# A graph-attention layer on eight cores: two passes over 512 rows become one pass over 1024

## The chip, the cores and the metric

The kernel runs on all 8 cores of one Trainium2 chip. Each core works alone on its own 1024 of the 8192 rows, and nothing is exchanged between cores. The time is the device time of the slowest core in microseconds (us). The engines of a core are named as in the profile: PE (TensorE, matmul), PEld (its weight load), DVE (VectorE), ACT (ScalarE), POOL (GpSimd), SP (SyncE, which here only issues DMAs).

## The reference

```python
Wh = h @ W_w.T                      # h is x, 8192 x 128
si = Wh @ a1
sj = Wh @ a2
e = si[:, None] + sj[None, :]
e = jnp.where(e >= 0, e, NEG_SLOPE * e)          # slope 0.2
e_masked = jnp.where(adj == 0, FILL_VAL, e)      # adj 8192 x 8192, int32
alpha = jax.nn.softmax(e_masked, axis=1)
agg = alpha @ Wh                                  # rows without an edge: 0
elu = jnp.where(agg > 0, agg, jnp.expm1(agg))
return _layer_norm(h + elu, gamma, beta)
```

## The kernel before

A core holds all of x (64 tiles of 128 columns of the adjacency, `x_sb`, each 128 numbers wide plus a 129th column) and streams its share of the transposed adjacency, 32 MB, through 20 buffers of 512 KB (`adj_sb`).

The exponentials are split so that no score matrix is ever exponentiated. Per column, the kernel makes a score, its gap to the largest score over all columns, and two factors, `q_cols` and `g_cols`. Per row it makes one number p. The weight of row i and column j is then min(max(p, g), adjacency bits): one SCALAR_TENSOR_TENSOR on DVE (line 471), in which the integer adjacency, read as bits, is 0 or a mask. The factor q goes into x: every x tile is multiplied by its q, and q itself fills the 129th column, so that one matmul gives both the numerator and the denominator of the softmax. W is applied afterwards to the 128-wide sums.

The stages, in order:

- **Scores.** x arrives in 11 groups (five of 8 tiles, then six of 4; line 232 issues them). DVE makes the scores of 48 tiles (line 554), POOL multiplies groups 1 and 4 of 8 tiles each (line 629) and ACT adds those up (line 418). DVE reduces to the maximum (lines 561, 563) with one PE matmul in between (line 337).
- **Entry.** ACT makes `rise` of the first 512 rows (line 367), q (424), g (425) and p of these rows (372), then copies q into the 129th columns (429). DVE scales the first 6 x tiles (571), POOL 18 tiles in three goes (608), ACT the other 40 one by one (360).
- **Two passes** of 512 rows. In a pass a step v takes one buffer, that is two x tiles by 512 rows: DVE makes two 512-wide weight instructions into one of 10 weight slots, PE does 8 matmuls (2 tiles, 4 blocks of 128 rows, line 259), one PSUM bank for each block. A matmul of float32 shows as two records in the trace, so 512 matmuls are 1024 records. The last step of pass 0 and the last two of pass 1 go block by block, so that block sums are finished one after the other.
- **Tail of pass 0**, spread over the steps of pass 1: ACT copies the sums out (377), PE transposes them (303), ACT copies (384), PE projects with W (312), ACT makes exp and relu (394, 400), DVE inverts the denominators (483, 486), adds (499, 508), takes statistics (515, 521, 526), POOL raises to the power -1/2 (615), DVE centres and scales (531, 541), SP stores (227).
- **Tail of pass 1**, behind its matmuls, in two parts of 2 blocks (`PARTS` 1 and 2). DVE inverts for both parts ahead of everything else, and copies the transposed sums of part 2 itself (492).

SP issues the loads in program order: a, w, all of x, adjacency 0 to 18, the three small tables of the tail (w_t, gamma, beta), then the rest. From buffer 20 on, a load waits until DVE has used what lies in its buffer.

## Time and profile before

| | |
|---|---|
| median of 3 runs | 157.03 us (156.47 to 157.44) |
| the profiled execution's own time | 156.67 us |
| its span, first to last instruction (slowest core, 2) | 154.9 us |
| spans of the eight cores | 152.9 to 154.9 us |
| mean granted TensorE clock of the cores | 0.932 to 0.943 |
| busy: PE 127.6, PEld 124.1, DVE 113.1, ACT 30.4, POOL 13.1 us | 82, 80, 73, 20, 8% of the span |
| DMA | 38.75 MB, mean 250 GB/s |

The span lies 1.8 us below the execution's own time. All rows below are of core 2 unless a group says otherwise. Starts are counted from the start of the span. In the chain of waits, a piece ends where the next one begins; in the timeline, a length runs to the end of an instruction, and neighbours on one engine overlap a little.

### The profile page before, as it was taken

Reading aid. Unit: us, or ns where it says so; the run is one execution under the profiler, and the core shown is the slowest. Engines: PE = TensorE matmul, PEld = TensorE weight load, DVE = VectorE, ACT = ScalarE, POOL = GpSimd, SP = SyncE. Lnnn points to the kernel's source line nnn. Section 1 sums busy time; section 2 is a strip of 40 time slices with the busy share of each in tenths; the row PEclk is TensorE's granted clock in tenths of the full one; section 3 lists DMA queues with packets and bytes.
Section 4 is the critical chain, followed back from the end, with each engine's and each line's share of the span. In section 5 each row is a group of like instructions: output and inputs, shape, how many; then the busy total and the mean of one; then the engine's idle time right before and its main releaser. Section 6 shows DMA issues by size and latency. Waiting matters only on the chain.

```text
span 154.9 us, 2766 instructions; the slowest of 8 cores (152.9 to 154.9 us)
## 1 busy us (share of the span) xinstructions
PE 127.6 (82%) x1070; PEld 124.1 (80%) x1070; DVE 113.1 (73%) x276; ACT 30.4 (20%) x107; POOL 13.1 (8%) x16
## 2 busy tenths in 40 slices
PE   0383003999999999999999999999999999999910
PEld 0260002999999999999999999999999999999710
DVE  0089996999999338897896499989999993000294
ACT  3156417999000000000000101005000000000430
POOL 2042504800000000000000000000002000000021
PEclk9999555589999999999999999999999999999995
DMA  2999999999998999999999999999999730000002
GB/s 34 210 301 317 287 358 335 339 353 332 343 344 187 220 338 331 347 304 320 356 325 353 329 293 318 336 352 352 321 326 308 277 91 0 4 0 0 0 0 68
DMA packets 12605, 38.75 MB, mean 250 GB/s; under 512 B 1456, under 2 KB 2992, under 8 KB 12592
## 3 DMA queue, kind: packets, MB, share of 16 engines
q1 hardware_dynamic: 12592, 38.57, 77.7%
q8 instruction: 8, 0.13, 0.4%
q14 instruction: 5, 0.04, 0.1%
HBM read 38.04 MB, written 0.52 MB: 249 GB/s over the span
## 4 chain that ended last, share of the span: by engine, by line
PE 78%; DVE 13%; DMA 4%; issue 1%; ACT 1%; SPq 1%; DVEq 0%; ACTq 0%
PE acc L259 76%; DVE wgt L554 9%; DMA x_sb<-x_tiles 4%; PE p_ps L303 1%; DVE work L541 1%; PE p_ps L312 1%; DVE stats L515 1%; DVE agg L508 1%; DVE work L499 1%; PE acc L337 1%; DVE wgt L471 0%; ACT xt_own L367 0%; DVE x_sb L571 0%; DVE work L531 0%; DVE s_cols L554 0%
## 5 line engine op out<-in xcount | busy, mean ns | idle before, releaser
L259 PE MATMUL acc<-x_sb,wgt 128*128 128x129 f32 x1024 | 117.9, 278 | 2.0 <-DVE wgt L471 1.9
L259 PEld LDWEIGHTS acc<-x_sb,wgt 128*128 128x128 f32 x1024 | 117.3, 195 | 2.4 <-ACT x_sb L429 2.2
L471 DVE SCALAR_TENSOR_TENSOR wgt<-p_ps,g_cols,adj_sb 128x512 f32<-128x512 f32 x128 | 86.8, 743 | 8.9 <-PE acc L259 5.2
L554 DVE CUSTOM_DVE_ANT_0 wgt<-x_sb,work 128x128 f32<-128x128 f32 x48 | 14.2, 363 | 8.5 <-DMA x_sb<-x_tiles 8.5
L377 ACT COPY sums<-acc 128x258 f32<-128x258 f32 x4 | 1.5, 374 | 85.1 <-PE acc L259 85.1
L483 DVE TENSOR_SCALAR den<-sums 128x2 f32<-128x2 f32 (+1 forms) x3 | 0.5, 170 | 20.0 <-ACT sums L377 20.0
L615 POOL TENSOR_TENSOR rstd<-var_eps,minus_half 128x2 f32<-128x2 f32 (+1 forms) x3 | 2.6, 860 | 118.9 <-DVE var_eps L526 118.9
L360 ACT ACTIVATE x_sb<-x_sb,q_cols 128x128 f32<-128x128 f32 x40 | 11.8, 386 | 0.0
L337 PEld LDWEIGHTS acc<-ident,top 128*128 128x128 f32 x2 | 0.5, 310 | 11.0 <-DVE top L561 11.0
L337 PE MATMUL acc<-ident,top 128*128 128x128 f32 x2 | 0.8, 502 | 10.2 <-DVE top L561 10.2
L608 POOL TENSOR_TENSOR x_sb<-x_sb,q_cols 128x768 f32<-128x768 f32 x3 | 5.1, 1722 | 7.8 <-ACT q_cols L424 7.8
L418 ACT ACTIVATE wgt<-wgt 128x128 f32<-128x128 f32 x16 | 4.7, 295 | 4.1 <-POOL wgt L629 4.1
L629 POOL TENSOR_TENSOR wgt<-x_sb,work 128x1024 f32<-128x1024 f32 x2 | 4.5, 2243 | 11.3 <-DMA x_sb<-x_tiles 11.3
L327 PE MATMUL acc<-ident,x_sb 128*128 128x128 f32 x8 | 2.0, 428 | 2.9 <-DMA x_sb<-x_tiles 2.9
L318 PE MATMUL acc<-w_sb,a_sb 128*128 128x128 f32 x2 | 0.8, 500 | 4.3 <-DMA w_sb<-w 4.3
L327 PEld LDWEIGHTS acc<-ident,x_sb 128*128 128x128 f32 x8 | 1.6, 224 | 3.2 <-DMA x_sb<-x_tiles 3.2
L318 PEld LDWEIGHTS acc<-w_sb,a_sb 128*128 128x128 f32 x2 | 0.5, 310 | 4.3 <-DMA w_sb<-w 4.3
L554 DVE DVE_READ_ACCUMULATOR2_ANT s_cols<- 128x1 f32 x48 | 3.7, 77 | 0.0
L418 ACT ACTIVATION_READ_ACCUMULATOR wgt<-wgt 128x1 f32 x16 | 3.0, 186 | 0.0
L394 ACT ACTIVATE work<-p_ps,rden 128x128 f32<-128x128 f32 x4 | 1.1, 367 | 9.2 <-PE p_ps L312 9.2
L333 PE MATMUL si_ps<-xt_own,work 128*128 128x512 f32 x4 | 2.6, 791 | 0.0
L384 ACT COPY xt_own<-p_ps 128x512 f32<-128x512 f32 (+1 forms) x2 | 1.0, 479 | 8.2 <-PE p_ps L303 8.2
(45 smaller groups left out, 35.9 us busy)
## 6 DMA issues: line engine op xcount, KB each, us to landing
adj_sb<-adj_t SPq DMA_DIRECT2D x64, 512.0 KB, 18.7
x_sb<-x_tiles SPq DMA_DIRECT2D x5, 516.0 KB, 9.0
x_sb<-x_tiles SPq DMA_DIRECT2D x6, 258.0 KB, 11.8
out<-work SPq DMA_DIRECT2D x1, 256.0 KB, 2.6
out<-work SPq DMA_DIRECT2D x2, 128.0 KB, 1.8
w_sb<-w SPq DMA_DIRECT2D x1, 64.0 KB, 3.1
wt_sb<-w_t SPq DMA_DIRECT2D x1, 64.0 KB, 17.5
gamma_sb<-gamma SPq DMA_DIRECT2D x1, 64.0 KB, 18.2
```

Source lines behind the costliest of these rows:

```text
L259: return nc.tensor.matmul(acc[:, b, 0:DB], weights_of(v)[:, h, b * P:(b + 1) * P], x_sb[:, v % PT * PAIR + h, :], start=v == PT and h == 0 ...
L303: mm = nc.tensor.transpose(blocks_of(k, turn_ps[k])[:, b - b0, :], sums[:, b, 0:D], ident[:, :])
L327: mm = nc.tensor.transpose(own_ps[g][:, b * P:(b + 1) * P], x_sb[:, g * GB + b, 0:D], ident[:, :])
L333: nc.tensor.matmul(si_ps[:, g, :], v1_wide, xt_own[:, g * GI:(g + 1) * GI], start=True, stop=True).then_inc(si_done, 1)
L337: nc.tensor.matmul(max_ps, top[:, 0:1].broadcast_to([P, P]), ident[:, :], start=True, stop=True).then_inc(max_done, 1)
L360: nc.scalar.activation(x_sb[:, t, 0:D], x_sb[:, t, 0:D], ACT.Copy, scale=q_cols[:, t:t + 1]).then_inc(t_act, 1)
L418: ins = nc.scalar.activation(pool_products[i][:, k, :], pool_products[i][:, k, :], ACT.Copy, accum_out=s_cols[:, n * XB + k:n * XB + k + 1])
L471: ins = nc.vector.scalar_tensor_tensor(out=weights_of(v)[:, h, :], in0=p_ps[:, g, :], scalar=g_cols[:, t:t + 1], in1=adj_sb[:, v % BUFS, h ...
L554: ins = nc.vector.tensor_tensor_reduce(slot[:, k, :], x_sb[:, first + k, 0:D], v2_row, 1.0, 0.0, ALU.mult, ALU.add, s_cols[:, first + k:fi ...
L608: nc.gpsimd.tensor_tensor(x_sb[:, first:end, 0:D], x_sb[:, first:end, 0:D], q_wide, ALU.mult).then_inc(t_pool, 1)
L615: nc.gpsimd.tensor_tensor(rstd[:, b0:b1], var_eps[:, b0:b1], minus_half[:, b0:b1], ALU.pow).then_inc(rstd_ready, 1)
L629: nc.gpsimd.tensor_tensor(pool_products[i], x_sb[:, n * XB:(n + 1) * XB, 0:D], v2_wide, ALU.mult).then_inc(xv_pool, 1)
```

## The change

One pass over all 1024 rows takes the place of the two passes.

- A step now takes one x tile by 1024 rows. DVE makes one 1024-wide weight instruction for a step (63 of them; tile 0 is made as two halves of 512, each with a semaphore of its own). There are 12 weight slots of one tile. PE does 8 matmuls a step as before, now 1 tile by 8 blocks.
- `acc` holds two blocks in each of 4 PSUM banks: the even block in columns 0 to 128, the odd block in columns 129 to 257. p of all rows is written over `si_ps`, which takes two banks.
- The last eight tiles go block by block: 8 matmuls finish a block.
- The tail has four parts of 2 blocks. PE puts the transposes and projections of parts 0 to 2 between the last blocks and behind them, and those of part 3 at the end. ACT takes all the transposed sums. DVE goes through the parts one after the other.
- All 64 x tiles are scaled by ACT. The first 8 go to a separate table, `own_scaled`, which leaves x as it was for the residual (`x_res` goes away, and the -1 moves into the add of the relu part). DVE and POOL scale nothing.
- p is made for all rows at the entry: `rise` of the first half on ACT and of the second half on DVE, both exponentials on ACT, then q.
- x comes in 10 groups (4, 4, six of 8, 4, 4 tiles), each contiguous in HBM. POOL takes groups 3 and 5.
- The three small tables are loaded behind adjacency 23 (was 18).

```diff
-PASSES = 2
-GI = ROWS // PASSES
-GB = GI // P
-PAIR = 2
-ENDS = (1, 2)
-WGT_SLOTS = 10
-PARTS = [(0, 0, GB), (1, 0, GB // 2), (1, GB // 2, GB)]
+BUFS = 20
+SLOTS = 12
+ENDS = 8
+GROUPS = [(0, 4), (4, 4), (8, 8), (16, 8), (24, 8), (32, 8), (40, 8), (48, 8), (56, 4), (60, 4)]
+POOL_GROUPS = (3, 5)
+LOADS = [f"x{n}" for n in range(len(GROUPS))]
+LOADS += [f"a{t}" for t in range(24)] + ["tail"] + [f"a{t}" for t in range(24, NT)]
+PARTS = [(0, 2), (2, 4), (4, 6), (6, 8)]
...
+        def acc_of(b):
+            return acc[:, b // 2, b % 2 * DB:(b % 2 + 1) * DB]
+        def table_of(t):
+            return own_scaled[:, t, :] if t < OWN else x_sb[:, t, :]
...
+            def product(t, b):
+                return nc.tensor.matmul(acc_of(b), wgt[:, t % SLOTS, b * P:(b + 1) * P], table_of(t), start=False,
+                                        stop=t == NT - 1, skip_group_check=True)
+            def tile(t):
+                if t > 0:
+                    pe.wait_ge(e_ready, t + 1)
+                pe.wait_ge(scaled, t + 1)
+                for b in range(OWN):
+                    if t == 0 and b % (OWN // 2) == 0:
+                        pe.wait_ge(half_ready, b // (OWN // 2) + 1)
+                    mm = product(t, b)
+                mm.then_inc(used, 1)
+            def end_block(b):
+                for t in range(NT - ENDS, NT):
+                    mm = product(t, b)
+                mm.then_inc(block_done, 1)
...
+            column_max()
+            clear()
+            for t in range(NT - ENDS):
+                tile(t)
+            pe.wait_ge(e_ready, NT)
+            pe.wait_ge(scaled, NT)
+            for b in range(OWN):
+                end_block(b)
+                if b >= 2:
+                    (turn, project)[b % 2](b // 2 - 1)
+            turn(3)
+            project(3)
...
+            def factors():
+                act.wait_ge(top_ready, 1)
+                act.wait_ge(si_done, 2)
+                rise_half(0)
+                act.wait_ge(gap_ready, 1)
+                nc.scalar.activation(g_cols[:, :], gap[:, :], ACT.Exp, scale=1.0 - SLOPE).then_inc(g_ready, 1)
+                p_half(0)
+                p_half(1)
+                nc.scalar.activation(q_cols[:, :], gap[:, :], ACT.Exp, scale=SLOPE).then_inc(q_ready, 1)
+            def join():
+                act.wait_ge(q_ready, 1)
+                nc.scalar.copy(own_scaled[:, :, D:DB], ...).then_inc(q_joined, 1)
+                nc.scalar.copy(x_sb[:, OWN:NT, D:DB], ...).then_inc(q_joined, 1)
...
+            take_sums(0)
+            for k in range(len(PARTS)):
+                take_turned(k)
+                if k + 1 < len(PARTS):
+                    take_sums(k + 1)
                 exponential(k)
                 positive(k)
...
+            def tile(t):
+                if t >= SLOTS:
+                    dve.wait_ge(used, t - SLOTS + 1)
+                dve.wait_ge(adj_loaded[t % BUFS], 16 * (t // BUFS + 1))
+                weights(t, slice(0, ROWS)).then_inc(e_ready, 1)
...
+            for k in range(len(PARTS)):
+                invert(k)
+                if k > 0:
+                    scale(k - 1)
+                for step in (add_exponential, add_positive, statistics, moments, variance, centre):
+                    step(k)
+            scale(len(PARTS) - 1)
```

At the entry, ACT's queue before, from the end of the score sums to the x tiles that it scales (`xt_own` here is `rise`, `p_ps` is p):

```order
7 L367 ACTIVATE xt_own<-si_ps,top 128x512
8 L424 ACTIVATE q_cols<-gap 128x64
9 L425 ACTIVATE g_cols<-gap 128x64
10 L372 ACTIVATE p_ps<-xt_own 128x512
11 L429 COPY x_sb<-q_cols 128x64
12 L360 ACTIVATE x_sb<-x_sb,q_cols 128x128 x40
```

The same place of ACT's queue in the changed kernel (`agg` is `rise`, `si_ps` is p):

```order
6 L302 ACTIVATE agg<-si_ps,top 128x512
7 L317 ACTIVATE g_cols<-gap 128x64
8 L308 ACTIVATE si_ps<-agg 128x512 x2
9 L320 ACTIVATE q_cols<-gap 128x64
10 L325 COPY own_scaled<-q_cols 128x8
11 L327 COPY x_sb<-q_cols 128x56
12 L333 ACTIVATE own_scaled<-x_sb,q_cols 128x128 x8
```

q went from ahead of the first exponential of p to behind the second, and the scaling of tile 0, which DVE did before, stands behind q on ACT.

At the end of the program, DVE's queue before, from the last weight instructions on (`den`, `rden`: the inversion; `xt_own<-p_ps`: the copy of the transposed sums):

```order
118 L471 SCALAR_TENSOR_TENSOR wgt<-p_ps,g_cols,adj_sb 128x512 x6
119 L483 TENSOR_SCALAR den<-sums 128x2
120 L486 RECIPROCAL rden<-den 128x2
121 L483 TENSOR_SCALAR den<-sums 128x2
122 L486 RECIPROCAL rden<-den 128x2
123 L492 COPY xt_own<-p_ps 128x256
124 L499 SCALAR_TENSOR_TENSOR work<-work,x_res 128x256
125 L508 TENSOR_TENSOR agg<-agg,work 128x256
```

DVE's queue in the changed kernel, from part 2 of the tail to the first step of the last part:

```order
123 L454 SCALAR_TENSOR_TENSOR work<-work,x_sb 128x256
124 L463 SCALAR_TENSOR_TENSOR agg<-agg,work 128x256
125 L471 BN_STATS stats<-agg 128x6 x2
126 L477 BN_AGGR mean_var<-stats 128x2 x2
127 L482 TENSOR_SCALAR var_eps<-mean_var 128x2
128 L488 SCALAR_TENSOR_TENSOR work<-agg,mean_var,gamma_sb 128x128 x2
129 L445 TENSOR_SCALAR den<-sums 128x2
130 L448 RECIPROCAL rden<-den 128x2
131 L498 SCALAR_TENSOR_TENSOR work<-work,rstd,beta_sb 128x128 x2
132 L454 SCALAR_TENSOR_TENSOR work<-work,x_sb 128x256
```

The inversion of the last part stood ahead of the adds of the part before it, and now stands behind that part's adds, statistics and centring.

ACT's queue at the end of the changed kernel, parts 2 and 3 (`xt_own<-misc_ps` and `xt_own<-acc`: the copies of the transposed sums; `work`: exp; `agg`: relu):

```order
23 L357 COPY xt_own<-misc_ps 128x256
24 L350 COPY sums<-acc 128x258
25 L365 ACTIVATE work<-col_ps,rden 128x128 x2
26 L371 ACTIVATE agg<-col_ps,rden 128x128 x2
27 L357 COPY xt_own<-acc 128x256
28 L365 ACTIVATE work<-acc,rden 128x128 x2
29 L371 ACTIVATE agg<-acc,rden 128x128 x2
```

The copy of the last transposed sums, which DVE made before, stands on ACT behind the four activations of part 2.

## Rows read from the trace of the kernel before

**Rows 1.** The page's part 5: line, engine, operation | busy, mean ns | idle before

```profile
L259 PE MATMUL acc<-x_sb,wgt 128*128 128x129 f32 x1024 | 117.9, 278 | 2.0 <-DVE wgt L471 1.9
L471 DVE SCALAR_TENSOR_TENSOR wgt<-p_ps,g_cols,adj_sb 128x512 f32<-128x512 f32 x128 | 86.8, 743 | 8.9 <-PE acc L259 5.2
L554 DVE CUSTOM_DVE_ANT_0 wgt<-x_sb,work 128x128 f32<-128x128 f32 x48 | 14.2, 363 | 8.5 <-DMA x_sb<-x_tiles 8.5
```

**Rows 2.** The page's part 2: PE's granted clock in 40 slices of 3.87 us

```profile
PEclk9999555589999999999999999999999999999995
```

**Rows 3.** The chain that ended last: start us, us, what (x: records)

```profile
26.91 60.37 PE acc L259 x516
...
87.30 6.96 PE acc L259 x60
...
103.64 0.89 PE p_ps L312 x8
104.53 40.21 PE acc L259 x360
144.74 0.22 PE p_ps L303 x2
```

**Rows 4.** The same chain on core 5, the matmuls of pass 0

```profile
26.77 59.21 PE acc L259 x516
```

**Rows 5.** Timeline of the scores: start us, us, engine, line, operation

```profile
15.15 2.32 POOL L629 TENSOR_TENSOR wgt<-x_sb,work 128x1024 f32<-128x1024 f32 x1 [3.05 <-DMA x_sb<-x_tiles]
...
15.37 2.25 DVE L554 CUSTOM_DVE_ANT_0 wgt<-x_sb,work 128x128 f32<-128x128 f32 x1
```

**Rows 6.** Busy time by window: PE, PEld, DVE, ACT, POOL, PEclk, DMA share, GB/s

```profile
12.00:16.00 4.00, 0.91 (x3) 0.08 (x1) 4.00 (x33) 2.45 (x16) 0.95 (x2) 0.88 0.96 311
...
26.00:30.00 4.00, 3.08 (x14) 3.12 (x15) 4.00 (x7) 3.97 (x15) 4.00 (x3) 0.50 1.03 347
```

**Rows 7.** Timeline of the entry, from the whole maximum to the first scaled tiles

```profile
23.94 0.29 DVE L563 TENSOR_REDUCE top<-acc 128x1 f32<-128x128 f32 x1 [0.89 <-PE acc L337]
...
24.33 0.69 ACT L367 ACTIVATE xt_own<-si_ps,top 128x512 f32<-128x512 f32 x1 [4.38 <-DVE top L563]
...
25.21 0.59 ACT L372 ACTIVATE p_ps<-xt_own 128x512 f32<-128x512 f32 x1
...
25.73 0.29 ACT L429 COPY x_sb<-q_cols 128x64 f32<-128x64 f32 x1
26.05 11.80 ACT L360 ACTIVATE x_sb<-x_sb,q_cols 128x128 f32<-128x128 f32 x40
```

**Rows 8.** Timeline of DVE behind the small tables, steps 19 to 21

```profile
56.55 4.17 DVE L471 SCALAR_TENSOR_TENSOR wgt<-p_ps,g_cols,adj_sb 128x512 f32<-128x512 f32 x6 [4.66 <-PE acc L259]
```

**Rows 9.** Timeline of the last 9 us, one row for each kind of step

```profile
146.33 0.63 ACT L394 ACTIVATE work<-si_ps,rden 128x128 f32<-128x128 f32 x2
146.50 0.17 DVE L486 RECIPROCAL rden<-den 128x2 f32<-128x2 f32 x1
...
146.85 0.63 ACT L400 ACTIVATE agg<-si_ps,rden 128x128 f32<-128x128 f32 x2
...
147.27 0.71 PE L312 MATMUL si_ps<-wt_sb,xt_own 128*128 128x128 f32 x4 [0.52 <-DVE xt_own L492]
147.65 0.42 DVE L508 TENSOR_TENSOR agg<-agg,work 128x256 f32<-128x256 f32 x1
148.02 0.62 ACT L394 ACTIVATE work<-si_ps,rden 128x128 f32<-128x128 f32 x2 [0.54 <-PE si_ps L312]
...
148.85 0.17 DVE L526 TENSOR_SCALAR var_eps<-mean_var 128x2 f32<-128x2 f32 x1
...
151.12 0.74 POOL L615 TENSOR_TENSOR rstd<-var_eps,minus_half 128x2 f32<-128x2 f32 x1 [1.20 <-DVE var_eps L526]
151.48 0.61 DVE L531 SCALAR_TENSOR_TENSOR work<-agg,mean_var,gamma_sb 128x128 f32<-128x128 f32 x2
...
152.00 0.61 DVE L541 SCALAR_TENSOR_TENSOR work<-work,rstd,beta_sb 128x128 f32<-128x128 f32 x2
```

530 lines of the change are left out of this document (205 added, 325 removed).

## The prediction

> **What bounds the kernel now.** I read three views in this order: the costliest groups, the chain that ended last, the timeline at both ends. PE works 117.9 us of 154.9 in the matmuls of line 259 and sits idle 2 us in front of them; DVE needs 86.8 us for the weights and waits in between [rows 1]. The chain says the same: one stretch of matmuls from 26.91 on, broken only by small transposes and projections [rows 3]. So the time is three pieces laid end to end: about 26.9 us until the first matmul, a stream of 1024 records, and 9 us behind the last one.
>
> In the stream, 360 records take 40.21 us, 0.1117 us each [rows 3]. All 1024 at this pace are 114.4 us. The first 516 take 60.37 instead of 57.64 [rows 3]: 2.7 us are lost because the stream starts at the lower clock level, 1.2 GHz, to which the clock fell in slice 5 of the 40 (15.5 to 19.4 us), when PE had little to do, and from which it returns in slice 9 (31.0 to 34.9 us) [rows 2]. Core 5 loses 59.21 - 57.64 = 1.6 us [rows 4]. The 60 records at the change of passes take 6.96 instead of 6.70 us [rows 3]. Transposes and projections inside the stream cost 0.44 (pass 0; half of it, for two blocks, is the 0.22 shown), 0.89 and 0.22 us [rows 3]. The last big matmul ends at 144.74 + 0.22 + 8 x 0.1117 = 145.85; call this point L. The tail behind it is 154.9 - 145.85 = 9.05 us.
>
> **Term 1, the scores: +0.1 us.** The maximum waits for DVE's 48 scores, 14.2 us busy in all [rows 1]. Two of them are stretched to 2.25 us, because POOL multiplies 8 tiles at that moment [rows 5]. The change still gives POOL 16 tiles and DVE 48. The stretch that matters is POOL's second: it starts at 15.15, when tiles 32 to 39 have landed [rows 5]. These same tiles are POOL's second group in the changed kernel, they arrive behind the same bytes, and behind them the same 24 tiles are left to DVE. What is different is what DVE still owes at 15.15. Before, nothing: it stood at tile 31. Now POOL's first go lies at tiles 16 to 23, which land about 11.5, so DVE starts on tiles 24 to 31 near 13.7 and at 0.21 us a tile owes one or two at 15.15: 0.1 to 0.4 us. The first group of 4 tiles instead of 8 lands over a microsecond earlier, but DVE then only waits for the next ones. If contiguous groups load faster, this term is negative (a rival, below). I take +0.1, range -1.0 to +0.4.
>
> **Term 2, the entry: +0.4 us.** Before, from the end of the maximum (23.94 + 0.29 = 24.23) to the first matmul (26.91) it takes 2.7 us. Now ACT's queue sets it. `rise` runs as before, 24.33 to 25.02, and g hides behind it. The two exponentials of p start 25.08 and, at the 0.52 us from start to start which the row of p and the copy behind it show (25.21 to 25.73) [rows 7], 25.60; q starts at 26.12 and takes a quarter of a microsecond; the two small copies behind it run 26.40 to 26.82 (0.29 for the last); then tile 0 is scaled, 0.39 us with the wait: 27.25. The first matmul starts near 27.3, 0.4 later. DVE has its first half of weights by 26.5 and the second by 27.15, so it isn't what PE waits for. Bounds: 0.2 if ACT's short steps overlap more, 0.6 if every wait between them costs 0.1. Behind this, ACT scales 64 tiles at 11.80 / 40 = 0.3 us each [rows 7], against 1.79 us or more for PE per step: hidden.
>
> **Term 3, the stream: -0.3 us.** The same 512 matmuls of the same shape: 114.4 us, and 2.7 us for the clock, which is drawn anew (1.6 to 2.7 between cores 5 and 2 [rows 3, 4]); for the slowest core I keep 2.7. Inside the stream lie three transposes and two projections of two blocks each, 3 x 0.22 + 2 x 0.45 = 1.56 us, against 1.55 before. The 0.26 us at the change of passes go.
>
> What has to stay hidden: the weights. Two 512-wide instructions a step cost 2 x 0.69 us [rows 8] (4.17 us for six, with 0.74 for the last to end); one 1024-wide instruction lies between half of a fixed part less and the same, 1.1 to 1.4 us. PE takes 16 x 0.1117 = 1.79. Either is cover enough, so the gain on DVE, 5 to 15 us in all, is worth nothing. Loads: the small tables hold up the adjacency by some 4.7 us, and step 19 gets its weights at 57.9 [rows 8] when PE reaches it at 26.91 + 2.7 + 19 x 1.79 = 63.6: 5.7 us to spare. (The row names PE as releaser, but PE was done with the slot long before; it was the load.) Five loads later, at 1.6 us each, this becomes 64.5 + 1.3 against 27.3 + 2.7 + 24 x 1.79 = 73: 7 us to spare. The last eight tiles need all weights when PE ends step 55, near 130; step 63 needs its slot from step 51, done near 123, and 1.3 us more.
>
> **Term 4, the tail: +1.3 us.** The last block ends at L as before; only two blocks (part 3) are then unprojected, as before. But part 2 ends with L now, not 1.1 us sooner, and the queues are ordered otherwise:
> - Projection of part 2 until L + 0.45; ACT's exp starts L + 0.48 (146.33 before, the same distance), relu ends L + 1.63 (146.85 + 0.63) [rows 9].
> - DVE: second add from L + 1.70, variance done 1.37 later (147.65 to 148.85 + 0.17) [rows 9]: L + 3.07. Centring of two blocks, then the inversion of part 3, two steps of 0.17: L + 3.9.
> - Only then may ACT start exp of part 3. Its data are there sooner: the copy of the transposed sums stands on ACT behind relu of part 2 and ends L + 1.97, the projection 0.75 later. So exp would start L + 2.75 by the data, and starts L + 3.95 by the inversion; before, 148.02 = L + 2.17 [rows 9].
> - Relu ends 1.15 later (L + 5.10), DVE's second add from L + 5.16, variance L + 6.53, POOL's power 0.08 + 0.74, gap 0.14, scaling 0.61: L + 8.10. The store and the end take 154.9 - 152.61 = 2.29 [rows 9]: L + 10.4.
>
> 10.4 against 9.05: +1.3, range +0.9 to +1.6.
>
> **Sum.** 0.1 + 0.4 - 0.3 + 1.3 = +1.5 us. The span becomes 156.4, its execution 158.2, and against the median of the runs, 0.36 us above that execution, 157.03 + 1.5 = 158.5 us. Its own range is 157.7 to 159.3.
>
> **The rivals.**
>
> *Faster loads of x.* Between 12 and 16 us x comes at 311 GB/s, the adjacency later at 347 [rows 6]. If contiguous groups reached that, 4.2 MB would be through 1.4 us sooner, and tiles 32 to 39 about 0.9; DVE, never far ahead, would follow. For it: the DMA share is 0.96 there, so the engines are busy and not fast. Against: a partition's run is 4 KB or 2 KB long before and after, only its neighbours in HBM move. Time: 158.5 - 1.0 = 157.5.
>
> *The shared banks.* The odd blocks' sums start at column 129 of a bank. No row shows a matmul that writes there; in the rows before, each block starts a bank. The nearest rows for a price are the pace in one bank for 8 records in a row, which costs nothing extra, and the slowest stretch at full clock, 6.96 / 60 = 0.116 against 0.1117 [rows 3]. If the 512 records of odd blocks cost 0.0043 us more each, it is 2.2 us, and the time 160.7, clearly slower. It decides from any extra that DVE and DMA don't hide, since PE has no slack at all. The Trainium skill, page "SBUF — State Buffer", section on the DMA port swizzle, says of PSUM that it has 8-byte lines of two fp32 values and that non-contiguous access slows matmuls; 129 columns from an odd start touch 65 such lines, as from an even one, so by this rule the cost is nothing and the sum stands, whereas it would be the rival's if an odd start counted as a break of contiguity.
>
> *The clock comes back early.* The clearing matmuls are twice as wide now (258 columns) and follow the maximum at once. If PE's work around 23 to 25 us lifted the clock before the stream starts, up to 2.7 us come back: 155.8, below the time before. Against: the clock stayed low until 31 us through PE's work at 23 us and four us of the stream itself [rows 2, 6], and PE stands idle again from 24.8 to 27.3.
>
> *The single pass starves PE.* With a margin of 5 us or more at every place I found, this needs an adjacency load late by that much.
>
> **Chances.** As computed 0.64; faster x 0.13; shared banks 0.11; clock early 0.07; starved or otherwise slow 0.05. About 1% is what a measurement of this kernel can tell from no change; slower by over 1% begins at 158.6, right above the forecast. So just under half of the first case counts as slower (0.30), together with the banks and the last case: 0.45. Faster by over 1% needs less than 155.5: 0.06. Within 1%: 0.49. The range runs from 157.1, below faster x and the low end of the forecast, to 160.0; it leaves out the early clock and most of the shared banks.
>
> **What the profile after would show.** Scores: POOL's second go near 15.2, the whole maximum at 24.2 or 24.3. Entry: first big matmul near 27.3 and its releaser ACT's first scaled tile. Stream: 0.1117 us a record for even and odd blocks, no waits behind the entry; DVE near 1.2 us a weight instruction and idle in between. Tail: ACT's last exp released by DVE's inversion, about 4 us behind the last block. The forecast is wrong if x lands at another pace, if the records of the stream cost something else, or if the last exp waits for PE and not for DVE.

## The result, and the profile after

The changed kernel takes 157.56 us in the median of 20 runs (157.02 to 158.22), the kernel before, run beside it, 156.96 us (156.43 to 157.44, 20 runs). The ratio is 1.004, with an interval of 1.0026 to 1.0054: 0.6 us slower, clear of the noise and well below the 1.5 us of the forecast. The time lies inside the whole range given (157.1 to 160.0), outside the 157.7 to 159.3 of the sum itself, and beside the 157.5 of the rival with faster x. Ratios, and the medians in this document, leave out executions in a slower state, of which there were two in the kernel with PE kept busy below, its profiled one among them, so that this profile is read on single cores only.

| us | before | after |
|---|---|---|
| the profiled execution's own time | 156.67 | 157.86 |
| its span, slowest core | 154.9 (core 2) | 156.1 (core 5) |
| spans of the eight cores | 152.9 to 154.9 | 154.6 to 156.1 |
| the column maximum begins, mean / latest core | 22.43 / 23.41 | 22.25 / 22.46 |
| from there to the first big matmul | 4.08 | 4.36 |
| from the first big matmul to the end of the last, mean / slowest | 118.25 / 118.94 | 118.29 / 119.09 |
| from there to the end of the span, mean | 9.08 | 10.29 |

The last four lines are read from the chain of waits of each core. The two profiled executions lie 1.2 us apart, the medians 0.6: one profile each is too little for a difference of this size, and the experiments below go by many executions. Over its 20 executions the changed kernel's spans average 155.15 us in the mean of the cores and 155.8 in the slowest core.

The page of the changed kernel, core 5: the granted clock and what the DMAs moved, in 40 slices of 3.9 us, then line, engine, operation | busy, mean ns of one | idle before.

```profile
PEclk9999555579999999999999999999999999999995
...
GB/s 36 232 286 325 318 347 341 333 345 332 340 339 298 320 190 262 360 318 318 338 333 343 351 285 292 320 355 362 312 340 310 209 0 4 0 0 34 34 34 34
...
L219 PE MATMUL acc<-x_sb,wgt 128*128 128x129 f32 x896 | 101.0, 275 | 0.0
...
L429 DVE SCALAR_TENSOR_TENSOR wgt<-si_ps,g_cols,adj_sb 128x1024 f32<-128x1024 f32 (+1 forms) x65 | 80.8, 1266 | 21.0 <-DMA adj_sb<-adj_t 19.0
...
L406 DVE CUSTOM_DVE_ANT_0 junk<-x_sb,work 128x128 f32<-128x128 f32 x48 | 13.2, 340 | 9.2 <-ACT work L376 5.9
L219 PE MATMUL acc<-own_scaled,wgt 128*128 128x129 f32 x128 | 17.5, 308 | 2.4 <-ACT own_scaled L333 2.4
```

Against [rows 1], DVE spends 6 us less on the weights, in half as many instructions, and now waits 19 us for loads. PE's one wait ahead of the stream is for ACT's first scaled tile (was DVE's weights). Behind it PE waits for nothing until the tail, as before.

The chain that ended last, core 5 (start us, us, what); it answers to [rows 3] and to the start of [rows 7].

```profile
22.44 0.23 DVE top L415
...
23.55 0.30 DVE top L420
...
23.87 0.69 ACT agg L302
...
24.70 1.01 ACT si_ps L308 x2
25.71 0.18 ACT q_cols L320
...
26.34 0.41 ACT own_scaled L333
...
26.80 108.61 PE acc L219 x944
135.40 0.22 PE misc_ps L249 x2
...
144.10 1.79 PE acc L219 x16
145.89 0.46 PE col_ps L261 x4
```

The entry runs down ACT's queue: `rise`, two exponentials of p, q, the small copies, tile 0. Sixteen records take 1.79 us, 0.1118 each, although half of these matmuls write to the upper part of a bank. The point L, where the last big matmul ends, is 145.89, against 145.85 before [rows 3]. Up to there nothing is lost; the span's 1.2 us lie in the tail.

Its timeline (start us, us, engine, line, operation), answering to [rows 9]:

```profile
146.37 0.63 ACT L365 ACTIVATE work<-col_ps,rden 128x128 f32<-128x128 f32 x2
...
147.56 0.43 DVE L463 SCALAR_TENSOR_TENSOR agg<-agg,work 128x256 f32<-128x256 f32 x1
...
149.56 0.17 DVE L448 RECIPROCAL rden<-den 128x2 f32<-128x2 f32 x1
...
149.82 0.62 ACT L365 ACTIVATE work<-acc,rden 128x128 f32<-128x128 f32 x2 [2.04 <-DVE rden L448]
...
151.01 0.42 DVE L463 SCALAR_TENSOR_TENSOR agg<-agg,work 128x256 f32<-128x256 f32 x1
...
152.46 0.72 POOL L532 TENSOR_TENSOR rstd<-var_eps,minus_half 128x2 f32<-128x2 f32 x1 [2.73 <-DVE var_eps L482]
153.21 0.61 DVE L498 SCALAR_TENSOR_TENSOR work<-work,rstd,beta_sb 128x128 f32<-128x128 f32 x2 [0.32 <-POOL rstd L532]
```

ACT stood idle for 2.04 us and started the last exponentials at L + 3.93, released by DVE's inversion. POOL's last power starts at L + 6.57; before it was 151.12 - 145.85 = L + 5.27 [rows 9].

### The profile page after: what moved, and what is told of

The parts are those of the page before. It is cut to its first block, busy times and chain, and to the rows that moved or that the text cites. A ratio compares the mean times of both kernels' runs of the same rounds, so it can differ in the third digit from the quotient of the medians.

```text
span 156.1 us, 2754 instructions; the slowest of 8 cores (154.6 to 156.1 us)
## 1 busy us (share of the span) xinstructions
PE 129.2 (83%) x1070; PEld 124.6 (80%) x1070; DVE 108.0 (69%) x217; ACT 36.5 (23%) x132; POOL 8.2 (5%) x14
## 2 busy tenths in 40 slices
DMA packets 12476, 38.74 MB, mean 248 GB/s; under 512 B 1456, under 2 KB 2992, under 8 KB 12464
## 4 chain that ended last, share of the span: by engine, by line
PE 77%; DVE 7%; DMA 6%; ACT 3%; issue 3%; SPq 2%; POOLq 0%; POOL 0%; DVEq 0%
PE acc L219 75%; DMA x_sb<-x_flat 6%; DVE junk L406 5%; SPq L172 1%; ACT si_ps L308 1%; PE col_ps L261 1%; PE misc_ps L225 1%; POOLq L47 0%; POOL rstd L532 0%; ACT agg L302 0%; ACT work L365 0%; DVE s_cols L406 0%; ACT agg L371 0%; DVE stats L471 0%; PE acc L261 0%
## 5 line engine op out<-in xcount | busy, mean ns | idle before, releaser
L219 PE MATMUL acc<-x_sb,wgt 128*128 128x129 f32 x896 | 101.0, 275 | 0.0
L219 PEld LDWEIGHTS acc<-x_sb,wgt 128*128 128x128 f32 x896 | 100.5, 192 | 0.0
L429 DVE SCALAR_TENSOR_TENSOR wgt<-si_ps,g_cols,adj_sb 128x1024 f32<-128x1024 f32 (+1 forms) x65 | 80.8, 1266 | 21.0 <-DMA adj_sb<-adj_t 19.0
L219 PEld LDWEIGHTS acc<-own_scaled,wgt 128*128 128x128 f32 x128 | 17.3, 223 | 2.9 <-ACT own_scaled L333 2.9
L406 DVE CUSTOM_DVE_ANT_0 junk<-x_sb,work 128x128 f32<-128x128 f32 x48 | 13.2, 340 | 9.2 <-ACT work L376 5.9
L219 PE MATMUL acc<-own_scaled,wgt 128*128 128x129 f32 x128 | 17.5, 308 | 2.4 <-ACT own_scaled L333 2.4
L333 ACT ACTIVATE x_sb<-x_sb,q_cols 128x128 f32<-128x128 f32 x56 | 16.5, 386 | 0.0
L225 PE MATMUL misc_ps<-ident,top 128*128 128x128 f32 x2 | 0.8, 501 | 10.2 <-DVE top L415 10.2
L342 ACT ACTIVATE products<-products 128x128 f32<-128x128 f32 x16 | 4.7, 297 | 4.6 <-POOL products L550 4.6
L550 POOL TENSOR_TENSOR products<-x_sb,work 128x1024 f32<-128x1024 f32 x2 | 4.4, 2176 | 10.6 <-DMA x_sb<-x_flat 10.6
L342 ACT ACTIVATION_READ_ACCUMULATOR products<-products 128x1 f32 x16 | 3.0, 188 | 0.0
```

Of the source, the lines that this page charges most:

```text
L219: return nc.tensor.matmul(acc_of(b), wgt[:, t % SLOTS, b * P:(b + 1) * P], table_of(t), start=False, stop=t == NT - 1, skip_group_check=True)
L225: nc.tensor.matmul(max_ps, top[:, 0:1].broadcast_to([P, P]), ident[:, :], start=True, stop=True).then_inc(max_done, 1)
L333: nc.scalar.activation(table_of(t)[:, 0:D], x_sb[:, t, 0:D], ACT.Copy, scale=q_cols[:, t:t + 1]).then_inc(scaled, 1)
L342: ins = nc.scalar.activation(products[:, i % 2, k, :], products[:, i % 2, k, :], ACT.Copy, accum_out=s_cols[:, first + k:first + k + 1])
L406: ins = nc.vector.tensor_tensor_reduce(junk[:, i % 2, k, :], x_sb[:, first + k, 0:D], v2_row, 1.0, 0.0, ALU.mult, ALU.add, s_cols[:, first ...
L429: return nc.vector.scalar_tensor_tensor(out=wgt[:, t % SLOTS, part], in0=si_ps[:, part], scalar=g_cols[:, t:t + 1], in1=adj_sb[:, t % BUFS ...
```

## The experiments

For each kernel the median, and the ratio to the kernel before on the same chip with its 95% interval (the medians of before there: 156.85 to 157.17 us). Every run also lists the span of each core. Averaged over all executions of a kernel, these separate small differences better than one profile; for the kernel before they are 154.2 us (mean of the cores) and 155.1 (slowest core), so the changed kernel is 0.95 us longer in the mean and 0.7 in the slowest core. The experiments ran on three chips: the first try of the tail's order, the entry in another order, the 512-wide weights and the warmed PE with the tables in their place on chip 8, the last kernel on chip 0, the other experiments on chip 1. The chip of the first pair of profiles, before and after, is not recorded. That matters wherever loads are compared, as will be seen.

**The kernel before once more**, unchanged.

> The kernel before, unchanged, for a second profile and the spans of its cores over many executions. Question: the profiles of before and after differ by 1.2 us in the slowest span and 1.34 us in the mean over the cores, the medians by only 0.6 us. Theory A (the profile of before was a fast draw, and my sum was too big because it was laid on its slowest core): the mean span over the cores is here near 154.4, not 153.84, and the maximum is reached by another core each time. Theory B (the two kernels differ in how far the cores lie apart): the mean stays near 153.9 and the slowest core lies 1.0 or more above it, against 0.63 in the executions of the changed kernel.

Measured: 156.97 us in 12 runs, 1.0001 (0.9982 to 1.0021); spans 154.2 and 155.1. Its profiled execution took 157.6 us against 156.67 of the first profile, with the same code. The slowest core is again core 2, and the row of its loads between 4 and 8 us (busy time of the engines, granted clock, DMA share, GB/s) says why:

```profile
4.00:8.00 4.00, 1.23 (x4) 0.93 (x4) 0.00 (x0) 0.43 (x2) 0.00 (x0) 1.00 0.95 193
```

This core reads 193 GB/s at the start, others up to 250. In the first profile of before, the three cores under 213 GB/s (0, 2 and 6) are those with the latest maxima, 22.8 to 23.4 us. So 0.9 us between two profiles of one kernel is chance, and the scores' start is a part of it.

**x in the old layout**, all else of the change kept.

```diff
-                rows = x_flat[first * P * DB:(first + count) * P * DB].rearrange("(p c) -> p c", p=P)
-                sp.dma_start(x_sb[:, first:first + count, :].rearrange("p b k -> p (b k)"), rows).then_inc(
+                sp.dma_start(x_sb[:, first:first + count, :], x_flat[:, first:first + count, :]).then_inc(
```

> The changed kernel with x in the old layout in HBM (a partition's 64 tiles in one row of 33 KB, groups cut out of it), all else the same. Theory A (contiguous groups even out the start of the loads: between 4 and 8 us the cores moved 192 to 265 GB/s before and 238 to 256 after): the first windows spread again, the whole maximum comes up to 1 us later on some cores, and the time is 0.3 to 0.8 us above the changed kernel, ratio 1.006 to 1.009. Theory B (it is the grouping, POOL's first go lying in a stretch in which DVE waits for x anyway): no change, ratio 1.003 to 1.005.

Measured: 158.31 us, 1.0084 (1.006 to 1.0108), +1.45 us; spans 155.55 and 156.48, 1.34 and 1.4 over the kernel before. This is the forecast sum. With the contiguous groups the same kernel costs +0.6. So what the forecast lacked is the layout of x, worth about 0.7 us (1.0084 against 1.004). A kernel with contiguous x on the same chip, the one with the early inversion below, stands at 1.0037, so this isn't a difference between chips. In the mean of the cores the layout is worth less, 0.4 us (155.55 against 155.15).

**The layout alone**, in the kernel before.

```diff
-                sp.dma_start(x_sb[:, first:first + count, :], x_tiles[:, first:first + count, :]).then_inc(
+                rows = x_tiles[first * P * DB:(first + count) * P * DB].rearrange("(p c) -> p c", p=P)
+                sp.dma_start(x_sb[:, first:first + count, :].rearrange("p b k -> p (b k)"), rows).then_inc(
```

> The kernel before with each group of x contiguous in HBM, groups as before. Theory A (contiguity): the slowest core's maximum over the columns comes at 22.5 instead of 23.4 us, and the time falls by 0.3 to 0.8 us, ratio 0.995 to 0.998. Theory B (grouping): ratio 0.999 to 1.001.

Measured: 156.59 us, 0.9979 (0.9964 to 0.9995), -0.3 us; spans 153.9 and 154.8. The sign is that of the rival. The size is 0.05 to 0.36% here and, from the two intervals of the pair above, about 0.16 to 0.72% there, so 0.3 to 0.5 us would fit both. GB/s of the loads, mean of the eight cores and, for the first stretch, the lowest core, each from one profile:

| us | before | old layout, changed kernel | after | contiguous, kernel before |
|---|---|---|---|---|
| 4 to 8, mean (lowest) | 232 (192) | 223 (210) | 248 (238) | 264 (236) |
| 8 to 12 | 309 | 293 | 291 | 295 |
| 12 to 16 | 300 | 322 | 316 | 315 |
| 16 to 20 | 308 | 309 | 325 | 318 |
| the maximum begins, mean | 22.43 | 22.55 | 22.25 | 22.20 |

Over the 16 us the contiguous kernels read 295 and 298 GB/s, the two others 287: 0.13 to 0.17 MB more, 0.4 to 0.6 us of loading at 300 GB/s. The number of DMA packets is the same in both layouts (12476 of the changed kernel, 12605 of the kernel before), and their size too. What about neighbouring rows in HBM makes them come sooner is not shown. On chip 1 the gain holds in every profile: 294 to 298 GB/s over the 16 us in the five kernels with contiguous groups, 287 and 289 in the two without. On chip 8 the four kernels with contiguous groups read 286 to 288 GB/s, and one core of them started at 199: there the layout doesn't bring the fast start, and since the old layout wasn't profiled on that chip, whether it brings anything is open.

**DVE's inversion a part ahead.** DVE inverts part k + 1 ahead of the adds of part k, which removes ACT's wait of 2.04 us.

```diff
+            invert(0)
             for k in range(len(PARTS)):
-                invert(k)
+                if k + 1 < len(PARTS):
+                    invert(k + 1)
```

> The changed kernel with DVE's inversion of the next part ahead of the adds of the present one, so that ACT's last exp no longer waits for it. My step said that this inversion holds exp of part 3 by 1.2 us, of which the tail would get back most. Theory A (the inversion bounds the tail): exp starts 1.2 us sooner and the time falls by about 1 us, ratio 0.997 to 0.999. Theory B (DVE's own queue is the bound: centring and scaling of part 2 stand ahead of the last adds): exp starts 1.2 us sooner but the last adds only 0.2 us, ratio 1.002 to 1.004.

Measured: 157.46 us, 1.0037 (1.0022 to 1.0052): nothing is won. The timeline of its core 1, where L is 145.55:

```profile
148.23 0.63 ACT L365 ACTIVATE work<-acc,rden 128x128 f32<-128x128 f32 x2 [0.80 <-PE acc L261]
...
149.53 0.62 DVE L498 SCALAR_TENSOR_TENSOR work<-work,rstd,beta_sb 128x128 f32<-128x128 f32 x2 [0.32 <-POOL rstd L534]
150.06 0.42 DVE L454 SCALAR_TENSOR_TENSOR work<-work,x_sb 128x256 f32<-128x256 f32 x1
150.59 0.42 DVE L463 SCALAR_TENSOR_TENSOR agg<-agg,work 128x256 f32<-128x256 f32 x1
```

The exponentials now start at L + 2.68, released by PE, as the forecast's line "by the data" had it. But DVE scales part 2 first, which waits for POOL, and adds at L + 5.04, against L + 5.12 after the change (151.01). The wait shown on ACT was real and worth 0.1 us: behind it DVE's own queue was late by as much.

**The tail's order, first try.** DVE takes the last transposed sums and inverts early, and scales part 2 behind the last variance.

```diff
+            invert(0)
             for k in range(len(PARTS)):
-                invert(k)
-                if k > 0:
+                if k < last:
+                    invert(k + 1)
+                if k == last - 1:
+                    take_turned(last)
+                if 0 < k < last:
                     scale(k - 1)
-                for step in (add_exponential, add_positive, statistics, moments, variance, centre):
+                for step in (add_exponential, add_positive, statistics, moments, variance):
                     step(k)
-            scale(len(PARTS) - 1)
+                if k == last:
+                    scale(k - 1)
+                centre(k)
+            scale(last)
```

> The changed kernel with DVE's queue of the tail in another order: inversion of the next part ahead of the adds, scaling of part 2 behind the statistics of part 3 (not ahead of its adds), and DVE instead of ACT copies the last transposed sums. Theory A (what bounds the tail is the work in DVE's queue between the last block and the last add; the inversion alone changed nothing): last adds at about L + 4.1 instead of 5.1 us, tail 9.4 to 9.6 us instead of 10.2, ratio to the kernel before 0.998 to 1.000. Theory B (the tail is set elsewhere, by POOL's power and the store): tail 10.1 or more, ratio 1.003 to 1.005.

Measured: 157.8 us, 1.0037 (1.0012 to 1.0063). The tail is 9.86 us in the mean of the cores, 0.4 shorter than after the change, but between the two expectations (9.4 to 9.6, or 10.1 and more), and the ratio didn't move. This is a run on chip 8: its last weights end at 127.8 to 129.8 us, and on core 1, the slowest, PE waits 0.7 us for them. Part 1's scaling stands behind the inversion and the copy and in front of part 2's adds, so these begin at 147.76, L + 1.81, though their data were there sooner, and part 2's two centrings stand ahead of part 3's adds.

**The tail's order, second try**: DVE's order of the kernel before. Part 1 is scaled first, then inversion and copy, and the centring of part 2 is cut in two and laid around the adds of part 3, where DVE would wait for ACT.

```diff
+            for k in range(last):
                 if k > 0:
                     scale(k - 1)
+                invert(k + 1)
+                if k == last - 1:
+                    take_turned(last)
...
+            b0, b1 = PARTS[last - 1]
+            add_exponential(last)
+            centre(last - 1, b0, b0 + 1)
+            add_positive(last)
+            centre(last - 1, b0 + 1, b1)
+            for step in (statistics, moments, variance):
+                step(last)
+            scale(last - 1)
+            centre(last, *PARTS[last])
+            scale(last)
```

> The changed kernel with DVE's queue of the tail arranged as in the kernel before: inversion of part 3 and the copy of its transposed sums ahead of the adds of part 2, scaling of part 1 ahead of both, adds of part 3 between the two centrings of part 2, scaling of part 2 behind the variance of part 3. In the first attempt scaling of part 1 stood behind the copy and held the adds of part 2 for 0.6 us. Theory A (the order of DVE's queue is the whole of term 4): tail 9.0 to 9.3 us instead of 10.2, ratio to the kernel before 0.996 to 0.999. Theory B (it is not): tail above 9.7, ratio above 1.001.

Measured: 156.71 us, 0.9991 (0.9971 to 1.001), 0.8 us less than after the change. The tail is 9.09 us, that of the kernel before (9.08). Timeline of core 5, L = 145.60:

```profile
147.77 0.63 ACT L365 ACTIVATE work<-acc,rden 128x128 f32<-128x128 f32 x2 [0.54 <-PE acc L261]
...
149.29 0.42 DVE L469 SCALAR_TENSOR_TENSOR agg<-agg,work 128x256 f32<-128x256 f32 x1
...
150.87 0.74 POOL L552 TENSOR_TENSOR rstd<-var_eps,minus_half 128x2 f32<-128x2 f32 x1 [1.21 <-DVE var_eps L488]
```

POOL's last power starts at L + 5.27, as before. The whole cost of the new tail is thus the order on DVE and ACT; the cut into four parts costs nothing itself.

**The entry in another order**: q ahead of p, and the second half of p behind tile 0.

```diff
+                nc.scalar.activation(q_cols[:, :], gap[:, :], ACT.Exp, scale=SLOPE).then_inc(q_ready, 1)
                 nc.scalar.activation(g_cols[:, :], ...)
                 p_half(0)
-                p_half(1)
-                nc.scalar.activation(q_cols[:, :], gap[:, :], ACT.Exp, scale=SLOPE).then_inc(q_ready, 1)
...
-            for t in range(NT):
+            scale_tile(0)
+            p_half(1)
+            for t in range(1, NT):
                 scale_tile(t)
```

> The changed kernel with q ahead of the exponentials of p on ACT, and the joining copies and the scaling of tile 0 ahead of the second exponential. Theory A (ACT's queue sets the entry, term 2): from the maximum over s_cols to the first matmul 4.0 to 4.1 us instead of 4.36, as in the kernel before, and PE doesn't wait for the second half of tile 0's weights. Theory B (the second half comes too late): the entry shrinks but a wait of up to 0.5 us stands in the stream behind 4 matmuls.

Measured: one execution, 161.58 us. The entry is 3.93 us on every core, 0.43 shorter, which shows ACT's queue as its cause. Seven cores end at 154.6 to 155.6 us; core 0 ends at 159.8. Its windows (same columns as above):

```profile
56.00:60.00 4.00, 4.00 (x38) 4.00 (x37) 3.18 (x4) 0.00 (x0) 0.00 (x0) 1.00 0.42 128
60.00:64.00 4.00, 4.00 (x38) 4.00 (x37) 0.74 (x1) 0.00 (x0) 0.00 (x0) 1.00 0.72 180
```

and what PE waited for on this core (us in total, times, longest; 2.0 us of it ahead of the first big matmul):

```profile
PE acc L219 <- DVE wgt L430: 5.2, 2, 3.2
```

For 8 us this core's loads ran at about half their rate or less. It is the stretch in which the small tables come, and it isn't this kernel's alone. After the change, too, between 56 and 60 us, seven cores fall to between 154 and 188 GB/s, and core 6 falls to 68 and stays at 133 until 64. In this run core 0 falls longest (the others 129 to 224, back at 268 to 320 behind 60 us). The core with the long fall is the one whose weights end last: 128.4 us on core 6 after the change, 131.8 here, where PE needs them at 128.5. PE stands still for 3.2 us, and behind that its granted clock is low again:

```profile
132.00:136.00 4.00, 4.00 (x24) 4.00 (x25) 0.00 (x0) 0.00 (x0) 0.00 (x0) 0.64 0.02 4
```

24 records in 4 us in place of 38: the first 48 behind the wait take 7.27 us, against 5.36 at 0.1117 each. So a late load costs its wait and 1.9 us of lower clock. Why the long fall meets this core or that one is not shown.

**Two 512-wide weight instructions a step** in place of one 1024-wide.

```diff
-                weights(t, slice(0, ROWS)).then_inc(e_ready, 1)
+                weights(t, halves(0))
+                weights(t, halves(1)).then_inc(e_ready, 1)
```

> The changed kernel with two 512-wide weight instructions for each tile instead of one 1024-wide, all else the same. Theory A (DVE's time is hidden under PE's): DVE busy rises by 5 to 9 us, stream and time are the same within 0.5 us. Theory B (the weight instructions bound some stretch): waits of PE for DVE appear and the stream grows by more than 1 us.

Measured: one execution, 158.73 us, 1% over the kernel before.

```profile
L429 DVE SCALAR_TENSOR_TENSOR wgt<-si_ps,g_cols,adj_sb 128x512 f32<-128x512 f32 x128 | 88.0, 744 | 17.5 <-DMA adj_sb<-adj_t 13.9
```

DVE is busy 7.2 us longer (88.0 against 80.8). Its last weights end at 128.2 to 130.6 us, 2 us later than after the change (126.3 to 128.4), but that is the chip and not the width: the two other kernels on chip 8 with the 1024-wide instruction and an unwarmed PE end theirs at 127.8 to 129.8 and at 128.1 to 131.8. Core 3, whose loads fell to 77 GB/s behind the small tables (slice 16 of its page), waits half a microsecond for them at the change to the last blocks. So the wide instruction is hidden, and a gain in time below 1 us is not excluded by one execution.

**PE kept busy during the scores**: zeros times zeros in bf16, 258 columns, into a bank that is free, ahead of the maximum and behind the clearing.

```diff
+            pe.wait_ge(consts_ready, 3)
+            warm(30)
+            pe.wait_ge(score_dve, 4)
+            warm(25)
+            pe.wait_ge(score_dve, 6)
+            warm(12)
             column_max()
             clear()
+            warm(14)
```

> The changed kernel with 67 matmuls of zeros (258 columns, bf16, into an unused bank) put between PE's score work and the whole maximum, and 14 behind the clearing, which compute nothing that is used. Theory A (the stream starts at 1.2 GHz because PE stood idle before it; work of any kind keeps the level): the granted clock is high when the stream starts, the stream takes 116 to 116.5 instead of 118.2 us, ratio 0.988 to 0.992. Theory B (matmuls of zeros don't hold the clock, or the level is set otherwise): stream 118, ratio 1.004. If they run at the low level they delay the maximum: up to 1 us more, ratio up to 1.010.

Measured: 159.0 us (158.49 to 159.91), 1.0114 (1.0067 to 1.016), slower. Where the clock stayed up and nothing else failed, core 3, the stream took 116.17 us, against 118.3. On the seven others PE then waited for the last weights, 0.8 us on core 5, about 2 on five cores and 3.9 on core 2, whose last weights ended at 130.5 us. A faster PE had met the late loads.

**The same, and the small tables behind all adjacency loads.**

```diff
-LOADS += [f"a{t}" for t in range(24)] + ["tail"] + [f"a{t}" for t in range(24, NT)]
+LOADS += [f"a{t}" for t in range(NT)] + ["tail"]
```

> The changed kernel with the matmuls of zeros as in the run with warmed PE, and with the three small tables loaded behind the last adjacency tile instead of behind tile 23. In the run with warmed PE alone the stream was 116.2 us on one core, but on the others PE waited up to 4 us for the weights of the last tiles, which end at 128 to 130.5 us. Theory A (the loads bound the block-by-block stage, which needs all 64 tiles at about 127 us, and the small tables hold up the adjacency by 4.7 us): the last weights end near 124 to 126 us, no core waits for them, stream 116 to 116.5 us on all cores, ratio 0.988 to 0.993. Theory B (PE's extra work or higher clock itself disturbs the cores): ratio above 1.000 again, with waits or a lower pace in the middle of the stream.

Measured: 155.45 us, 0.9899 (0.9858 to 0.994): faster than both kernels, and 2.1% (3.4 us) from the run above. That run was on chip 8 and this one on chip 1, so the 3.4 us are not the place of three small loads alone. What the place does is seen on one chip: the last weights end at 123.6 to 126.4 us, 124.7 in the mean of the cores, against 126.4 to 127.2 for the three changed kernels of chip 1 with the tables behind adjacency 23. And the fall is gone: between 56 and 60 us every core reads 311 to 330 GB/s. PE waits for weights on core 1 only, 0.2 us. The warmed PE with the tables in their old place wasn't run on chip 1. The page's clock line and, from the slowest core's chain, the stream:

```profile
PEclk9999559999999999999999999999999999999985
```

```profile
27.66 105.69 PE acc L223 x944
```

944 records at 0.1117 us are 105.4, so 0.3 us are lost where core 5 lost 3.2 after the change. The stream takes 116.17 us on seven cores and 116.33 on core 1. Of the 2 us won, part goes again on three cores: the matmuls of zeros that stand in PE's queue ahead of the maximum's transposition delay it, and the entry takes 4.25, 4.34 and 5.49 us there against 4.05 on the others.

**The same for the kernel before**, with contiguous x.

```diff
+            pe.wait_ge(consts_ready, 3)
+            warm(56)
+            pe.wait_ge(score_dve, 4)
+            warm(50)
+            pe.wait_ge(score_dve, 6)
+            warm(24)
...
                 if v == 0:
+                    warm(32)
                     clear()
```

> The kernel before with contiguous groups of x and with matmuls of zeros (129 columns, bf16) ahead of and behind the whole maximum: 130 and 32, which compute nothing that is used. Its last steps need their loads up to 12 us later than those of the changed kernel. Theory A (loads starve only the stage of eight tiles): no wait in the stream, which takes 116 to 116.6 us instead of 118.4, ratio 0.985 to 0.988. Theory B (the loads bound every kernel whose PE runs at the high level all the time): PE waits for weights near the end here too, ratio 0.992 or more.

Measured: 155.01 us, 0.9879 (0.9846 to 0.9912). The stream is 116.60 us on seven cores, against 118.4 with contiguous x alone. So the lost clock was a cost of both kernels, and not of the change. Core 4 lost 0.7 us in waiting for weights at 59.9 us, behind its small tables, where its loads had fallen to 45 GB/s (48 to 52 us) and 123 (52 to 56). The zeros delayed the maximum here as well, on five cores, by 0.9 to 2.3 us.

**All together**: contiguous x, tables last, warming matmuls, q first, the tail in the order of before.

```diff
+            warm(45)
+            warm(16)
+            warm(10)
+            warm(14)
...
+                nc.scalar.activation(q_cols[:, :], gap[:, :], ACT.Exp, scale=SLOPE).then_inc(q_ready, 1)
...
+            scale_tile(0)
+            p_half(1)
...
+            invert(0)
+            for k in range(last):
```

> The changed kernel with all that helped: DVE's queue of the tail as in the second attempt (tail 9.1 instead of 10.2 us), q and the scaling of tile 0 ahead of the second exponential of p (entry 3.9 instead of 4.36 us, less with a warm PE), the small tables behind the adjacency, and matmuls of zeros ahead of the stream, 45, 16 and 10 ahead of the maximum (they were 30, 25 and 12 and delayed it on four cores by up to 2 us) and 14 behind. Theory A (the terms add): mean span over the cores 152.94 - 1.1 - 0.4 - 0.4 = 151.0 us, time about 153.3, ratio 0.975 to 0.980. Theory B (a PE that ends 4 us sooner runs into the loads, whose last weights end at 124 to 126 us, again): waits of PE for weights behind 120 us, ratio 0.983 or more.

Measured: 154.42 us (153.9 to 155.15), 0.985 (0.9825 to 0.9875): 2.4 us faster than the kernel before and 3.0 than the changed one by the ratios; spans 152.0 and 152.7. Clock line of its page, then core 2's waits of PE, then its first matmuls:

```profile
PEclk9999995999999999999999999999999999999996
```

```profile
PE acc L223 <- DVE wgt L441: 1.2, 2, 0.9
```

```profile
25.23 2.19 PE L223 MATMUL acc<-own_scaled,wgt 128*128 128x129 f32 x16 [0.88 <-DVE wgt L441]
25.45 4.57 DVE L441 SCALAR_TENSOR_TENSOR wgt<-si_ps,g_cols,adj_sb 128x512 f32<-128x512 f32 x4 [0.37 <-ACT si_ps L319]
...
27.69 1.49 PE L223 MATMUL acc<-own_scaled,wgt 128*128 128x129 f32 x11 [0.27 <-DVE wgt L441]
```

It falls short of what was expected, 0.975 to 0.980. The mean span is 1.2 us below that of the same kernel with only the tables last and PE warmed when the two profiles are compared (151.8 against 153.0), and the tail alone gives that (9.1 against 10.2). The entry gives 0.4 on top (3.88 us in the mean against 4.29) and the stream takes it back (116.7 against 116.2). The rows show where, on six of the eight cores. Of the 1.2 us, 0.9 stand ahead of the first big matmul and belong to the entry. Behind it the 16 records of tile 0 are followed by the next only 2.46 us later, where 16 records take 1.79: the second half of p is made behind the scaling of tile 0, DVE's weights come later by that, and 0.67 us are lost (0.48 on core 5), more than the 0.43 that the entry is shorter by. In the kernel with the new entry alone, in which PE goes through tile 0 at the lower clock, no such gap stands behind tile 0. So the better order of the entry depends on the clock. No core waits for weights behind 120 us, which the second expectation had asked for.

## Why the forecast of 1.5 us missed

**Term 1, the scores (+0.1), failed.** The grouping was costed right: in the old layout the maximum begins at 22.55 us in the changed kernel and at 22.43 and 22.49 in two profiles of the kernel before, +0.1. POOL's second go again stretches one of DVE's scores to 2.25 us, now from 14.63. (By the Trainium skill, page "GPSIMD Engine Reference", section 1, POOL shares its SBUF interface with VectorE and contends with instructions that read two SBUF inputs, as these scores do; the trace agrees.) What the term left at nothing is the new layout of x: with it the maximum begins at 22.25 us in the mean, 0.2 sooner than before and not 0.1 later, and on the core that ends last at 22.44 against 22.83. It stood among the rivals with -1.0 us and 0.13, held down by the argument that each partition's run stays 4 KB or 2 KB. The argument is true of the packets and doesn't decide: with nothing but the layout changed, the time falls by 0.3 us in the kernel before and by 0.7 in the changed one, with the loads 8 to 11 GB/s faster over 16 us. The rival's number, 157.5, was met, and its grounds were not: it expected the gain at 12 to 16 us, from loads at 347 GB/s, and the loads of that stretch came at 316. Where the rival was weighed, the row read was that from 12 to 16 us [rows 6], and of one core. The gain is largest in the first 4 us of loading (15 to 41 GB/s between a contiguous and an old layout among the four profiles), and the maximum of the latest core comes forward more than the mean (22.46 after, 23.02 in the old layout, 23.41 before).

**Term 2, the entry (+0.4), had the mechanism** and measured +0.28 on every core (4.36 against 4.08), inside its 0.2 to 0.6. Each step of ACT stands where it was put; those between the maximum and tile 0 lie 0.1 closer together. The reordered entry took 0.43 off, which confirms the queue.

**Term 3, the stream (-0.3), can't be told from 0 in one pair of profiles.** The mean of the cores moved by +0.04 us. The clock's loss is drawn anew by core (1.6 to 3.2 us) and drowns 0.26. Over all profiles with an unwarmed PE and no wait of a microsecond, three of the kernel before (118.25, 118.73, 118.43) and five of the changed one with its wide weights (118.29, 118.14, 118.18, 118.59, 118.30), the means lie 0.17 apart in the forecast's direction, less than profiles of one kernel differ by (0.5). With the clock held up the two kernels' streams are 116.17 and 116.60 us, 0.43 apart in the direction of the term. The rival of the shared banks is out: 16 records of an odd or even block take 1.79 us, as the sum had them. By the rule on PSUM lines which the prediction takes from the Trainium skill, page "SBUF — State Buffer", section on the DMA port swizzle, they were to cost nothing more; the trace agrees. The clock did not return early: it stays at the half level until slice 9, as before [rows 2].

**Term 4, the tail (+1.3), measured +1.2** (10.29 against 9.08 in the mean; 10.21 on core 5 against 10.4 forecast). The forecast's steps are there: last exponentials at L + 3.93 (forecast 3.95), second add at L + 5.12 (5.16), power at L + 6.57 (6.61). Yet its reading, that the inversion bounds, is half the reason. DVE's queue was as late as ACT's wait, and only both together gave 1.2 us back.

**Why +1.5 became +0.6.** In the old layout the stages measure +0.1, +0.3, about 0 and +1.2, together 1.6, and the time +1.45; the small misses of entry, tail and stream nearly cancel, which is luck. The layout of x takes off 0.7 in the time. Of this, 0.3 to 0.4 us are the earlier maximum: on chip 1 it begins, in the mean, at 22.55 in the old layout and at 22.18 and 22.28 us in two changed kernels with contiguous x, and the mean span falls by 0.4. The rest is that the slowest core lies only 0.6 us above the mean after the change, where it lies 0.8 to 0.9 above it in every other variant of either kernel with an unwarmed PE and more than one execution, contiguous or not. Why it does there stays open.

**The margin of the loads was overrated.** The forecast had step 63's weights ready near 124, 5.7 us ahead of PE. They ended at 126.3 to 128.4, so 1.4 to 3.2 us ahead of PE on seven cores and just in time on core 6 (128.43, its block-by-block matmuls start at 128.48). The working had stopped at single early steps and never added up the last loads. Nothing came of it in the changed kernel; in the kernel with a faster PE on chip 8 it cost all that had been won.

## What to carry to other kernels

When a wait on the critical path is found, follow the queue of the engine that consumes its result: in this tail, removing the wait alone gave 0.1 us and the order behind it 0.8. A layout that leaves packets and bytes as they are can still speed the first microseconds of loading, and with eight cores look at the latest core and not the one on the page. Small loads in the middle of a stream cost it margin, on one core far more than on the others, so put them where nothing waits behind them. Compare loads on one chip only: here two chips differ by as much as the layouts do. Before a bound engine is made faster, work out when the last input of its stream is ready, since the margin there decides whether the gain stays.

## What the hardware showed beside this

- **The clock can be held up with work on zeros.** Without it the granted clock is 0.50, 1.2 GHz, from slice 5 to slice 8, in which PE had little to do and then began its stream; with small bf16 matmuls on zeros in that time, and the tables last, it is back at 0.9 or more from slice 7 on, and the stream is 2.1 us shorter. The Trainium skill, page "TensorE: Matmul & The Clock Gate", Part 1, says that the throttled state is the default and that activity releases it; the runs agree, and show that the activity needn't be of use.
- **The clock record can miss a fall.** In the kernel with the early inversion, core 4 is listed with a granted clock of 0.983. Its row from 26 to 30 us, and that of core 5 after the change, in the same stretch:

```profile
26.00:30.00 4.00, 3.26 (x15) 3.27 (x16) 3.85 (x5) 3.97 (x15) 0.00 (x0) 1.00 1.00 324
```

```profile
26.00:30.00 4.00, 3.21 (x15) 3.21 (x16) 3.85 (x5) 3.97 (x15) 0.00 (x0) 0.50 1.00 342
```

  Both do 15 records in 3.2 to 3.3 us, 0.21 to 0.22 us each, the pace of the lower level; one record says 1.00. Count records before believing a high clock.
- **Three small loads halve the rate of a stream of large ones, on every core.** The tables are 64 KB each. While they come, 4 us, the changed kernels read 129 to 224 GB/s on most cores, where they read about 300 to 350 around it, and with the tables last 311 to 348 in the same stretch. In every profile of a changed kernel with the tables in the stream but three, single cores fall further: to 68 and 133 GB/s in successive stretches of 4 us on core 6 after the change, 69 and 162 on core 2 of the tail's second try, 125 and 164 on core 3 with the 512-wide weights.
